# Layer-3 MLP: the first product's bias added in the bank by TensorE, gelu read from the bank, the rounding in two half rows

## The diff under test

The F1 bias becomes a product of depth 1, which opens the bank's accumulation: one row of 1/step for each token (times the bias row) is added to the integer product, so that one multiplication by the step, done as the scale of the gelu on ScalarE, gives step * product + bias. A new step SCF, behind XU, brings the column of 1/step onto one partition: VectorE computes f1_inverse, TensorE multiplies it with the identity, ScalarE copies the result to dq. VectorE's pass over each bank goes. HQ takes the maximum of the two halves one after the other, each as soon as its gelu is done, and rounds them as two instructions; the transposes of a half wait for that half alone. The list of turns has the two SCF steps put in and is otherwise as it was.

```diff
+        f1_inverse = [sb(f"f1_inverse{s}", [P, TT]) for s in R]
...
 # TensorE
+                    elif stage == "SCF":
+                        pe.wait_ge(f1_scales[s], 1)
+                        for t in range(TT):
+                            ins = nc.tensor.matmul(o[0:1, t * P:(t + 1) * P], f1_inverse[s][:, t:t + 1], ident, start=True, stop=True)
                     elif stage == "F1":
                         t, h = divmod(i, 2)
+                        wait_drained(pe, s, l, "SCF")
+                        pe.wait_ge(fc1_rows_loaded, 16)
+                        nc.tensor.matmul(o[:, :], dq[s][0:1, t * P:(t + 1) * P], bfc1_rows[0:1, h * BANK:(h + 1) * BANK], start=True, stop=False)
                         wait_drained(pe, s, l, "XU")
                         pe.wait_ge(w_ready, 3)
-                        ins = dense(o[:, :], [src[:, k, t * P:(t + 1) * P] for k in range(KT)], [w1[l][:, k, h * BANK:(h + 1) * BANK] for k in range(KT)])
+                        ins = dense(o[:, :], [src[:, k, t * P:(t + 1) * P] for k in range(KT)], [w1[l][:, k, h * BANK:(h + 1) * BANK] for k in range(KT)], start=False)
                     elif stage == "HT":
-                        pe.wait_ge(hq_ready[s], t + 1)
+                        pe.wait_ge(hq_ready[s], i + 1)
...
 # ScalarE
+                    elif stage == "SCF":
+                        wait_full(act, s, l, stage)
+                        drain(nc.scalar.copy(dq[s][0:1, :], o[0:1, 0:GT]), s, l, stage)
                     elif stage == "F1":
                         t, h = divmod(i, 2)
-                        wait_drained(act, s, l, stage, i)
-                        a = hid3[s][t][:, h * BANK:(h + 1) * BANK]
-                        nc.scalar.activation(a, a, ACT.Gelu).then_inc(gelu_out[s], 1)
+                        wait_full(act, s, l, stage, i)
+                        act.wait_ge(f1_scales[s], 1)
+                        drain(nc.scalar.activation(hid3[s][t][:, h * BANK:(h + 1) * BANK], o, ACT.Gelu, scale=q_step[s][:, 2, t:t + 1]), s, l, stage, i)
...
 # VectorE, LX2 of layer 3
-                                link(nc.vector.tensor_scalar(q_step[s][:, 2, :], q_step[s][:, 2, :], w_step[:, 4:5], None, ALU.mult))
+                                nc.vector.tensor_scalar(f1_inverse[s][:, :], q_scale[s][:, :], w_scale[:, 4:5], None, ALU.mult)
+                                nc.vector.tensor_scalar(q_step[s][:, 2, :], q_step[s][:, 2, :], w_step[:, 4:5], None, ALU.mult).then_inc(f1_scales[s], 1)
...
-                    elif stage == "F1":
-                        t, h = divmod(i, 2)
-                        wait_full(dve, s, l, stage, i)
-                        dve.wait_ge(fc1_rows_loaded, 16)
-                        drain(nc.vector.scalar_tensor_tensor(out=hid3[s][t][:, h * BANK:(h + 1) * BANK], in0=bank(s, l, stage, i)[:, :], scalar=q_step[s][:, 2, t:t + 1],
-                                                             in1=bfc1_rows[:, h * BANK:(h + 1) * BANK], op0=ALU.mult, op1=ALU.add), s, l, stage, i)
                     elif stage == "HQ":
-                        dve.wait_ge(gelu_out[s], 2 * i + 2)
-                        quantise(s, 1, hid3[s][i].unsqueeze(1), i).then_inc(hq_ready[s], 1)
+                        halves_of = [hid3[s][i][:, h * BANK:(h + 1) * BANK] for h in range(2)]
+                        m, sc, step = q_max[s], q_scale[s][:, 0:1], q_step[s][:, 1, i:i + 1]
+                        wait_drained(dve, s, l, "F1", 2 * i)
+                        link(nc.vector.tensor_reduce(m[:, 0, 0:1], halves_of[0], AX.X, ALU.max, apply_absolute_value=True))
+                        link(nc.vector.tensor_scalar(m[:, 2, 0:1], m[:, 0, 0:1], Q_EPS, 1.0 / 127.0, ALU.max, ALU.mult))
+                        wait_drained(dve, s, l, "F1", 2 * i + 1)
+                        link(nc.vector.tensor_reduce(m[:, 1, 0:1], halves_of[1], AX.X, ALU.max, apply_absolute_value=True))
+                        link(nc.vector.scalar_tensor_tensor(out=step, in0=m[:, 1, 0:1], scalar=1.0 / 127.0, in1=m[:, 2, 0:1], op0=ALU.mult, op1=ALU.max))
+                        link(nc.vector.reciprocal(sc, step))
+                        for a in halves_of:
+                            nc.vector.tensor_scalar(a, a, sc, MAGIC, ALU.mult, ALU.add).then_inc(hq_ready[s], 1)
```

More of the change, by code:

```diff
@@ L73, in stream_steps @@
         steps += [(l, "YQ", 0)] * (l == 3) + [(l, "YT", 0)] + [(l, "SCO", 0)] * (l == 3)
-        steps += [(l, "O", 0), (l, "LN2", 0), (l, "LX2", 0), (l, "XU", 0)]
+        steps += [(l, "O", 0), (l, "LN2", 0), (l, "LX2", 0), (l, "XU", 0)] + [(l, "SCF", 0)] * (l == 3)
         if l < 3:
@@ L95 @@
 TURNS_TAKEN = ("0002110200100100201011112001111000211122010010120011120112111001120110101000110100102011011011011012012021122211001010"
-               "0200120010101100110101011101001010012001001210010221111201112100122010121011102111000111011110010010101010111001001020"
-               "100010201000111100110000000010011000")
+               "0200120010101100110101011101001010012001001210010221111201112100122010121011102111000111011110010010101010111001001102"
+               "01000102010001111001100000000010011000")
 def schedule():
@@ L270, in build @@
             [sem(f"{n}{s}") for s in R] for n in ("x_stored", "stats_ready", "rstd_ready", "xm_ready", "probs_ready", "bias_added", "dequantised"))
-        x_updated, exp0_in, exp0_out, silu_in, yq_ready, gelu_out, hq_ready = (
-            [sem(f"{n}{s}") for s in R] for n in ("x_updated", "exp0_in", "exp0_out", "silu_in", "yq_ready", "gelu_out", "hq_ready"))
+        x_updated, exp0_in, exp0_out, silu_in, yq_ready, f1_scales, hq_ready = (
+            [sem(f"{n}{s}") for s in R] for n in ("x_updated", "exp0_in", "exp0_out", "silu_in", "yq_ready", "f1_scales", "hq_ready"))
         queries_ready, even_keys_ready, odd_keys_ready, values_ready, q0_ready, x_scaled = (
@@ L424, in _, with dense @@
             def _(pe):
-                def dense(o, stationary, moving):
+                def dense(o, stationary, moving, start=True):
                     for k, (a, b) in enumerate(zip(stationary, moving)):
-                        ins = nc.tensor.matmul(o, a, b, start=(k == 0), stop=(k == len(moving) - 1))
+                        ins = nc.tensor.matmul(o, a, b, start=(start and k == 0), stop=(k == len(moving) - 1))
                     return ins
@@ L990, in _ @@
                         wait_full(dve, s, l, stage)
+                        dve.wait_ge(const_loaded, 16)
                         o = bank(s, l, stage)[:, :].rearrange("p (c t) -> p c t", t=T)
```

## What the kernel has to compute

```python
def act_quant(x):
    s = 127.0 / jnp.clip(jnp.max(jnp.abs(x), axis=-1, keepdims=True), EPS)
    xq = jnp.clip(jnp.round(x * s), -128, 127) / s
    return x + lax.stop_gradient(xq - x)

def weight_quant(w):
    s = 1.0 / jnp.clip(jnp.mean(jnp.abs(w)), EPS)
    wq = jnp.clip(jnp.round(w * s), -1, 1) / s
    return w + lax.stop_gradient(wq - w)

def bitlinear(x, w, b):
    return act_quant(x) @ weight_quant(w).T + b
...
qkv = bitlinear(xn, w_qkv, b_qkv)...
o = softmax(q @ k.T * hd ** (-0.5)) @ v
x = x + bitlinear(o, w_proj, b_proj)
xn = adaln(x, c, g2, w_ada2, b_ada2)
h = jax.nn.gelu(bitlinear(xn, w_fc1, b_fc1), approximate=False)
x = x + bitlinear(h, w_fc2, b_fc2)
```

## The kernel as it stood

| what | value |
|---|---|
| time, median of 2 runs | 283.64 us (282.65 to 284.62) |
| profiled execution: its time; its span (core 5, the slowest) | 287.04 us; 285.2 us |
| spans of the 8 cores | 274.5 to 285.2 us |
| TensorE matmul busy | 225.6 us (79%) |
| VectorE busy | 183.9 us (64%) |
| ScalarE busy | 122.6 us (43%) |
| GpSimd busy | 56.3 us (20%) |

### Profiler output for the unedited kernel

One profiled execution on the slowest core, in us unless ns is written; L12 is line 12 of the kernel. 1 busy time (PEld: TensorE's weight loads), 2 busy tenths in 40 slices (PEclk: granted clock), 3 DMA queues, 4 the chain that ended last, 5 costly groups with the idle time before them and its releaser, 6 DMA issues.

```text
span 285.2 us, 4495 instructions; the slowest of 8 cores (274.5 to 285.2 us)
## 1 busy us (share of the span) xinstructions
PE 225.6 (79%) x1682; PEld 170.9 (60%) x1682; DVE 183.9 (64%) x432; ACT 122.6 (43%) x208; POOL 56.3 (20%) x70
## 2 busy tenths in 40 slices
PE   0198988859997859999788787999885988864472
PEld 0156674445756648888677665888764776532161
DVE  2398765694389387181627857826779397898840
ACT  0422133211495323554348661437493553553251
POOL 4024013342310342011110002424103002113000
PEclk9999996888999997999979997999998555779779
DMA  6997425429990196023200000048002000000001
GB/s 101 236 311 260 114 54 132 163 83 315 187 303 22 25 323 211 0 101 122 75 0 2 2 0 2 1 61 316 2 0 76 1 2 0 2 1 5 13 18 39
DMA packets 6949, 26.25 MB, mean 92 GB/s; under 512 B 1200, under 2 KB 1848, under 8 KB 5624
## 3 DMA queue, kind: packets, MB, share of 16 engines
q1 hardware_dynamic: 6704, 25.73, 30.7%
q0 software_dynamic: 224, 0.23, 0.4%
HBM read 25.21 MB, written 0.75 MB: 91 GB/s over the span
## 4 chain that ended last, share of the span: by engine, by line
PE 37%; DVE 24%; issue 21%; POOL 9%; ACT 2%; DMA 2%; SPq 2%; ACTq 0%; DVEq 0%; POOLq 0%
PE bankD L427 9%; PE bankY L427 7%; PE bankT L427 4%; PE bankS L602 4%; DVE xm L871 3%; POOL rstd L840 3%; POOL xs L848 3%; DVE q_max L879 3%; DVE peak L1076 3%; PE bankY L576 3%; DMA cols<-in_cols 2%; PE bankT L567 2%; DVE probs L1079 2%; PE bankS L559 2%; POOL mod_rows L795 1%
## 5 line engine op out<-in xcount | busy, mean ns | idle before, releaser
L840 POOL TENSOR_TENSOR rstd<-var_eps,minus_half 128x2 f32<-128x2 f32 x16 | 14.0, 873 | 90.3 <-DVE var_eps L969 87.8
L848 POOL TENSOR_TENSOR xs<-xs,mod 128x512 f32<-128x512 f32 x14 | 17.8, 1268 | 23.6 <-DVE xm L883 12.6
L740 ACT ACTIVATE probs<-probs 128x512 f32<-128x512 f32 x24 | 14.9, 629 | 17.2 <-DVE probs L1079 16.8
L567 PE MATMUL bankT<-squares,probs 128*128 128x128 f32 x96 | 16.5, 307 | 6.5 <-ACT probs_t L746 4.0
L576 PEld LDWEIGHTS bankY<-v_heads,probs_t 128*64 128x64 f32 x384 | 14.5, 152 | 7.7 <-DVE xm L1088 4.3
L481 PE MATMUL bankD<-squares,xm 128*128 128x128 f32 x40 | 7.2, 309 | 14.5 <-DVE xm L871 13.6
L576 PE MATMUL bankY<-v_heads,probs_t 128*64 128x34 f32 x384 | 16.8, 239 | 2.1 <-DVE xm L1088 1.9
L427 PE MATMUL bankY<-w_att,x_t 128*128 128x256 f32 x64 | 15.7, 389 | 2.9 <-issue 2.9
L567 PEld LDWEIGHTS bankT<-squares,probs 128*128 128x128 f32 x96 | 11.8, 155 | 10.2 <-ACT probs_t L746 6.1
L871 DVE SCALAR_TENSOR_TENSOR xm<-xm,rstd,mod 128x256 f32<-128x256 f32 x32 | 14.6, 497 | 5.0 <-POOL rstd L840 4.9
L559 PE MATMUL bankS<-k_heads,q_t 32*64 32x128 f32 x192 | 14.6, 298 | 1.2 <-DVE probs L1079 0.6
(11 more groups left out here) (199 smaller groups left out, 530.3 us busy)
## 6 DMA issues: line engine op xcount, KB each, us to landing
mod<-mods SPq DMA_DIRECT2D x14, 512.0 KB, 6.7
region<-in_raw SPq DMA_DIRECT2D x4, 1024.0 KB, 10.9
w<-in_w SPq DMA_DIRECT2D x2, 1024.0 KB, 8.9
mlp<-in_w SPq DMA_DIRECT2D x2, 1024.0 KB, 8.8
w_att<-in_w_att SPq DMA_DIRECT2D x6, 256.0 KB, 10.1
region<-in_w_mod SPq DMA_DIRECT2D x1, 1536.0 KB, 12.6
mlp<-in_w_mod SPq DMA_DIRECT2D x1, 1536.0 KB, 16.4
w_att<-in_w_att SPq DMA_DIRECT2D x2, 768.0 KB, 14.7
```

The costliest lines, as they stand in the source:

```text
L567: ins = nc.tensor.transpose(o[:, c * P:(c + 1) * P], probs[s][:, i % 2, c * P:(c + 1) * P], ident)
L740: nc.scalar.activation(probs[s][:, i % 2, :], probs[s][:, i % 2, :], ACT.Exp).then_inc(probs_ready[s], 1)
L840: nc.gpsimd.tensor_tensor(rstd[s][:, :], var_eps[s][:, :], minus_half[:, :], ALU.pow).then_inc(rstd_ready[s], 1)
L848: nc.gpsimd.tensor_tensor(xs[s][:, :, :], xs[s][:, :, :], mod[s][h][:, 3:4, :].to_broadcast([P, TT, D]), ALU.add).then_inc(bias_added[s], 1)
```

## Expected

No engine alone was taken to bound the last 40 us, but the hand-over chain VectorE to TensorE to ScalarE; -2.2 + 1.0 + 0.5 + 1.6 - 0.3 = +0.6 us gave 284.2 us, range 281.0 to 287.2 us.

## On the chip

The kernel now needs 5.8% more time.

| | before | after |
|---|---|---|
| time, median | 284.61 us (10 runs) | 300.40 us (11 runs) |
| ratio | | 1.0578 (95% interval 1.0535 to 1.0621) |
| spans of the 8 cores in the profile | 274.5 to 285.2 us | 285.5 to 298.5 us |
| TensorE busy, slowest core | 225.6 us | 246.2 us |
| VectorE busy, slowest core | 183.9 us | 182.2 us |

The kernel is 5.8% slower.

The account below looks back on a forecast made before the run.

Parts of the forecast that it names:

- the tail has a clock of 0.7 to 0.9, so some 1.2 us: Last 40 us, TensorE: each of the eight added f32 bias products costs some 1.2 us at that clock.
- The size of a product: Bias product of 512 columns on TensorE: 0.9 us near full clock, up to 1.8 us at half, doubled from 456 ns.
- VectorE's eight passes: Passes over the F1 banks, 0.75 us each, removed: about 2.2 us saved on the path, plus stream 0's dequantisation, about 1.4 us.
- by perhaps 0.5 us: Stream 1's last two bias products on TensorE delay stream 0's XU by this much.
- some 10.2 us after xm is ready: Stream 0's first HT in the last MLP starts then, against 8.6 us before; 1.6 us are lost.
- Rounding by half rows gives back 0.3 us for the last tile: Last tile's rounding by halves: claimed to give back about 0.3 us.
- The way to a slower end: TensorE stays at half clock, eight products cost 14 us against 6 us saved: 291 us; slower by over 2% had chance 0.08.

## Afterwards

### Why the prediction was wrong

The prediction was 284.2 us, no change; the kernel takes 300.4 us.

The main cause is the depth of the eight new products on TensorE, which add the bias as a sum over one row. With them TensorE stays at 1.2 GHz (0.50 in the granted clock) from 220 us to between 283 and 289 us on six of the eight cores; the cores of the kernel before were back at 2.4 GHz, with some dips, between 237 and 251 us. With the same eight products at depth 128, same columns and same sum, the kernel takes 286.9 us and all cores are at 2.4 GHz through stream 0's F1, the first product of the MLP that comes last; with them at depth 1 it takes 300.4 us. So some 13 of the 16 us come with the depth; the other 3 come with having the products at all, since without them the kernel takes 283.8 us. Most of the 13 us is the clock. A small part, 1 to 2 us by an estimate from seven products on the path that are each 0.2 to 0.3 us longer at one and the same clock, is the depth by itself.

As far as the spans tell, what costs is the half clock at the end. With the products left out, four of the eight cores were at half until 256 to 263 us too, with spans (278.2 to 280.2 us) like those of the other four (273.6 to 280.7 us).

Point by point:

- *The step that failed: "the tail has a clock of 0.7 to 0.9, so some 1.2 us" for each product.* It took the clock of the kernel before as given. The change sets the clock: a product took 2.00 us on the chain, seven of them 14.0 us, and the pair of F1 products behind each 0.97 us, against 0.43 us at the full clock that depth 128 had. Putting the products into the old kernel, with all else unchanged, made it 299.8 us.
- *The size of a product, 0.9 us at full and 1.8 us at half clock, from doubling a 256-column f32 product.* Close for depth 128, where the chain has 0.86 and 1.71 us, but in part by luck: the 456 ns that were doubled are the mean of one instruction's record, a product is two instructions (16 for the eight products), and the records overlap (48 of them in 14.5 us of busy time). At depth 1 the products took 1.03 to 1.06 us up to the next product at full clock (on the fastest core of the profile), and 2.00 us at half.
- *VectorE's eight passes, 2.2 us on the path in the attention and 1.4 us in the last MLP.* With the products left out and everything else of the change kept, the kernel took 283.8 us, the ratio to the kernel before being 1.0021 (0.9993 to 1.0049): the saving did not show. VectorE's busy time was 182.0 us against 183.9 us before, where eight passes of 0.75 us are 6.0 us. Two new items on that path were not in the sum, or too small in it: a VectorE operation on two values for each partition that took 1.24 us, twice, and a product of 1.01 us that brings 1/step onto one partition. Whether they are all of it was not tried.
- *Stream 1's products delay the transposes of stream 0's MLP input (XU) "by perhaps 0.5 us".* XU came 4.4 us late: its input xm was ready at 266.8 us and TensorE came to it at 271.15 us. TensorE takes its work in the fixed order, and the queue of a half-clock engine was longer than thought.
- *Stream 0's first transposes of rounded hidden values (HT) some 10.2 us after xm is ready.* The terms named for it, 1.8 us and four times 1.2 and 1.0 us, make 10.6 us, a slip of 0.4 us that changes nothing here. HT came 18.6 us after (266.8 to 285.34 us): the delay of XU, XU and the product that brings 1/step onto one partition, then four products of 2.0 us and four pairs of 0.97 us. With depth 128 the same stretch, from the first bias product to HT, took 5.4 us (266.63 to 272.02 us) instead of 11.7 us (273.64 to 285.34 us). The first tile's HT stands behind TensorE's F1 of the second tile, so releasing it by half rows had nothing to give.
- *Rounding by half rows gives back 0.3 us for the last tile.* It gave nothing: from the first maximum to the first transposes the chain has 2.56 us (290.07 to 292.63 us), against 2.45 us before (275.33 to 277.78 us).
- *The way to a slower end, named in one sentence: the clock stays at half and all eight products pay in full.* This is what happened. It was priced at 291 us, too low: it set 6 us saved on VectorE against the products, and this saving did not show. Without it the sentence's own 14 us would have come to some 298 us (an estimate: 283.6 and 14). The 14 us themselves agree with the chain partly by luck, seven products of 2.0 us for eight of 1.8 us. The rest of the way to 300.4 us was not taken apart.

The Trainium skill, "TensorE: Matmul & The Clock Gate", Part 1, ties the clock to how busy TensorE has recently been, with sustained work as what releases the throttle. Here TensorE was busy for 10.00 of 10 us (275 to 285 us) at a clock of 0.50, so the measurement decides: with these products, being busy in time did not bring the clock back. With the products on 128 rows, at 8.66 of 10 us busy (265 to 275 us), the clock was 1.00. Nor are products of depth 1 the only work that goes with half clock: the slowest core of the kernel before had 0.50 from 220 to 240 us, with TensorE busy in 18.70 of 20 us. The same page of the Trainium skill, in the table of "Why this matters for your kernels", says that a single product of depth 32 takes as long as one of depth 128. At one clock the trace agrees in that the small depth is no cheaper (depth 1 was 0.2 to 0.3 us longer); with the clock that came with it, a product took 2.00 us where depth 128 had 0.86 us.

### What to carry to other kernels

A product of depth 1 is not only as long as a full one: a train of them can hold TensorE at half clock, and then the TensorE work around them costs about twice as much too (0.97 for 0.43 us here). When a row has to be added on TensorE, address 128 rows (with a broadcast row divided by 128 the kernel took 286.9 us, with zeros in 127 of them 286.5 and 287.8 us) or leave it to an engine with time to spare, and look at the granted clock of the stretch, not only at the busy share. Before moving work off an engine, sum the new hand-overs too: here eight VectorE passes of 0.75 us were gone and the kernel without the products was no faster.

### What the runs showed of the hardware

- The clock went with the rows that the bias products address. At 128 rows it rose between 238 and 249 us on all eight cores, whether all stationary rows held values or 127 were zero, and stream 0's F1 ran at 1.00: with all rows filled from its first product on, on every core, with 127 zeros on six cores so and on the other two from its third product on. At one row it stayed at half until 283 to 289 us on six cores with TensorE busy in up to 10.00 of 10 us, and on the two cores where it had risen it fell again, at about 265 and 273 us, during the products. Two products alone did not bring it down: on the fastest core two of stream 1's ran at full clock (1.06 us each, from 238.1 and 241.6 us) with other work between them, and the clock fell later, when TensorE had been idle since 243.9 us. How many rows between 1 and 128 are enough was not tried.
- The f32 products of 512 columns were longer at depth 1 than at depth 128 at one and the same clock: 2.00 against 1.71 us at half, 1.03 to 1.06 against 0.86 us at full. No run here shows why.
- A VectorE multiplication of two f32 values for each partition took 1.33 us in the kernel after, and it ended together with a GpSimd addition that had begun beside it. Timeline of VectorE, then of GpSimd (core 4):

```profile
241.07 0.22 DVE L994 TENSOR_SCALAR f_inverse<-q_scale,w_scale 128x2 f32<-128x2 f32 x1
241.20 1.33 DVE L995 TENSOR_SCALAR q_step<-q_step,w_step 128x2 f32<-128x2 f32 x1
```

```profile
241.23 1.27 POOL L861 TENSOR_TENSOR xs<-xs,mod 128x512 f32<-128x512 f32 x1 [3.62 <-DVE xm L896]
```

The line ahead, of the same form, took 0.22 us; so did the kernel before's own q_step operation, which started 0.17 us before the GpSimd addition (262.06 and 262.23 us). The new operation ahead of it moved q_step beside the addition. That the addition is what held it up is argued from the two ending together, at 242.5 us; no run here took the addition away to test it. The Trainium skill, "SBUF — State Buffer", section "SBUF: two separate sides", describes a port pair that GpSimd shares with some VectorE operations (those in a two-port mode, or with two SBUF inputs against a GpSimd operation that reads SBUF), held by whichever starts first for its whole instruction. The common end agrees with it. Which started first the trace leaves open: q_step's record begins 0.03 us ahead of the addition's, but the operation ahead of q_step runs until 241.29 us.
